# First attention: the value transposes one step later, the query projection in two halves, and the output weights split one unit-step earlier

### What is the reference?

```python
B, L, D = x.shape                       # 4, 512, 512
proj = x @ W_qkv
q, k, v = jnp.split(proj, (NQ * HD, (NQ + NKV) * HD), axis=-1)   # NQ 32, NKV 8, HD 64
q, k = rope(q), rope(k)
attn = jnp.einsum('bqhmd,bkhd->bhmqk', q, k) * sm_scale
attn = jnp.where((q_pos >= k_pos) & (q_pos < k_pos + SW), -jnp.inf, attn)
w = softmax(concatenate([attn, sink]))[..., :-1]
out = jnp.einsum('bhmqk,bkhd->bqhmd', w, v).reshape(B, L, NQ * HD)
return out @ W_out
```

### What was edited?

Three things move. The value transposes go from the late turn of step 3 to the early turn of step 4, and VectorE's reading of them (`v_split`) from the end of step 3 to the start of step 4. The projection q0, three pieces of four matmuls before (early 4, late 4, early 5), becomes two pieces of six (late 4, early 5). On GpSimd the spreading of the denominators goes ahead of two candidate computations, from step 2 to step 1; and the split of the output weights goes from steps 0 and 1 of unit b = 1 to step 7 of unit b = 0, on ScalarE and GpSimd alike.

```diff
 early_turn (TensorE)
                 if st == 4 and this:
-                    pe.wait_ge(v_done, u + 2)
-                    project("q0", b + 1, 0, 4)
+                    if before:
+                        pe.wait_ge(o_norm, 2 * u)
+                    else:
+                        pe.wait_ge(rope_in, NBLOCK * u + 4)
+                    stand(s, pe)
+                    transpose_v()
                 if st == 5 and this:
-                    project("q0", b + 1, 8, 12)
+                    project("q0", b + 1, 6, 12)
 late_turn (TensorE)
-                if st == 3 and this:
-                    if before:
-                        pe.wait_ge(o_norm, 2 * u)
-                    else:
-                        pe.wait_ge(rope_in, NBLOCK * u + 4)
-                    stand(s, pe)
-                    transpose_v()
                 if st == 4 and this:
-                    project("q0", b + 1, 4, 8)
+                    pe.wait_ge(v_done, u + 2)
+                    project("q0", b + 1, 0, 6)
 GpSimd
                         rope_rest(NBLOCK * u + 2, full)
+                    if st == 1 and before:
+                        spread_out(2 * u - 1)
+                    if st == 1 and this:
                         for i in (1, 2):
                             candidate(u, i)
                             put_candidate(b, i)
-                        if b == 1:
-                            weight_rest(3 * g + 2, raw_o, wo[0][:], wo[1][:])
-                    if st == 2 and before:
-                        spread_out(2 * u - 1)
...
                     if st == 7 and this:
                         candidate(u, 7)
                         put_candidate(b, 7)
+                        if b == 0:
+                            weight_rest(3 * g + 2, raw_o, wo[0][:], wo[1][:])
 ScalarE
-                    if st == 0 and b == 1:
+                    if st == 7 and b == 0:
                         if before:
-                            act.wait_ge(out_m, QT * (u - 1))
+                            act.wait_ge(out_m, QT * u)
                         weight_split(2 * g + 2, raw_o, wo[0][:])
 VectorE
                         add_halves(g, b, st)
+                    if st == 4 and this:
+                        v_split(u + 1, (b + 1) % 2)
                     if this if st >= 3 else before:
...
-                    if st == 3 and this:
-                        v_split(u + 1, (b + 1) % 2)
```

### Where does the old version spend its time?

How to read it: one execution, slowest core, us unless ns; L and a number is a source line. 1 busy time by engine, 2 the same in 40 slices (tenths; PEclk the granted TensorE clock), 3 DMA queues, 4 the chain that set the end, 5 groups by cost and what they waited for, 6 DMA issues and landing times. The chain is left out here.

```text
span 2722.0 us, 37511 instructions
## 1 busy us (share of the span) xinstructions
PE 2468.7 (91%) x12364; PEld 1927.8 (71%) x12364; DVE 1982.7 (73%) x3273; ACT 1567.5 (58%) x3725; POOL 1254.2 (46%) x1109
## 2 busy tenths in 40 slices
PE   4899999999999999999986899997899998799997
PEld 3677777777777777777765667775677786688886
DVE  2788888888888888888875877776576766434544
ACT  2777777777777777777763333333575664432331
POOL 2676767767677676676762210100121121345443
PEclk7999999999999999999997999998999999899999
DMA  3222222222222221222212222211422331200000
GB/s 111 63 51 59 63 55 63 51 59 64 53 63 51 59 67 51 63 51 59 67 43 105 83 74 65 69 52 62 102 62 55 70 70 24 70 24 16 15 1 31
DMA packets 109899, 157.79 MB, mean 58 GB/s; under 512 B 15120, under 2 KB 55568, under 8 KB 109200
## 3 DMA queue, kind: packets, MB, share of 16 engines
q1 hardware_dynamic: 109712, 155.47, 21.4%
HBM read 59.86 MB, written 19.01 MB: 29 GB/s over the span
## 5 line engine op out<-in xcount | busy, mean ns | idle before, releaser
L784 DVE TENSOR_REDUCE b_mx<-S 128x2 f32<-128x1024 f32 x256 | 312.6, 1221 | 88.9 <-PE S L440 87.7
L831 DVE TENSOR_TENSOR b_pT_lo<-T,b_pT_hi 128x512 fp32r<-128x512 f32 x512 | 329.6, 684 | 64.3 <-ACT b_pT_hi L708 61.4
L677 ACT ACTIVATE b_probs<-S,b_nm 128x512 f32<-128x512 f32 x512 | 350.7, 699 | 0.0
L708 ACT CAST b_pT_hi<-T 128x512 fp32r<-128x512 f32 x512 | 274.8, 588 | 42.9 <-PE T L454 39.2
L454 PE MATMUL T<-ident,b_probs 128*128 128x128 f32 x2048 | 270.6, 276 | 18.0 <-ACT b_probs L677 18.0
L454 PEld LDWEIGHTS T<-ident,b_probs 128*128 128x128 f32 x2048 | 239.3, 141 | 62.4 <-ACT b_probs L677 32.4
L471 PE MATMUL O<-b_pT_hi,b_v 128*128 128x512 f32 x512 | 213.7, 417 | 9.5 <-DVE b_pT_lo L831 9.4
L506 POOL TENSOR_TENSOR b_rope_x<-b_rope_x,b_cos 128x512 f32<-128x512 f32 (+1 forms) x98 | 161.0, 1643 | 127.5 <-DVE b_rope_s L812 127.4
L471 PE MATMUL O<-b_pT_lo,b_v 128*128 128x512 f32 x512 | 202.0, 395 | 0.0
L440 PE MATMUL S<-b_kl,b_qs 128*128 128x512 f32 x512 | 183.7, 440 | 0.0
L329 PE MATMUL M<-xT_hi,b_wq_hi 128*128 128x512 f32 x392 | 166.0, 423 | 16.4 <-POOL b_wq_lo L557 11.7
(11 more groups left out here) (255 smaller groups left out, 7182.9 us busy)
## 6 DMA issues: line engine op xcount, KB each, us to landing
b_qs<-b_rope_h SPq DMA_DIRECT2D x130, 128.0 KB, 2.3
b_qs<-b_rope_l SPq DMA_DIRECT2D x130, 128.0 KB, 2.3
d_q_raw<-in_w_ternary SPq DMA_DIRECT2D x96, 128.0 KB, 2.2
b_idx<-in_idx SPq DMA_DIRECT2D x33, 260.0 KB, 2.7
b_kh<-b_rope_h SPq DMA_DIRECT2D x66, 128.0 KB, 2.3
b_kl<-b_rope_l SPq DMA_DIRECT2D x66, 128.0 KB, 2.3
w<-b_wsel SPq DMA_DIRECT2D x32, 260.0 KB, 2.0
e_kh<-e_hi SPq DMA_DIRECT2D x64, 128.0 KB, 2.4
```

What stands on the lines that cost most here:

```text
L677: last = nc.scalar.activation(probs[:, h % 2, t, :], s.S[:, 2 * ((st - 1) % 2) + i, :], ACT.Exp, bias=nm[:, h % 2, t:t + 1], scale=SCALE, ...
L708: nc.scalar.copy(pT[0][:, i, :], s.T[:, i, :]).then_inc(t_hi, 1)
L784: nc.vector.reduce_max(mx[:, st % 2, :], s.S[:, 2 * (st % 2):2 * (st % 2) + 2, :], AX.X).then_inc(mx_done, 1)
L831: nc.vector.tensor_tensor(pT[1][:, i, :], s.T[:, i, :], pT[0][:, i, :].bitcast(F32), ALU.subtract).then_inc(t_lo, 1)
```

### What were the times without the change?

| what | value |
|---|---|
| time, median of 3 | 2719.86 us |
| profiled execution: own time / span | 2723.83 / 2722.0 us |
| granted TensorE clock, whole span | 0.967 |
| busy over the span: TensorE / VectorE / ScalarE / GpSimd | 91% / 73% / 58% / 46% |
| stretch 100 to 1425 us (first attention): TensorE busy | 1244.72 of 1325.00 us |
| same stretch: VectorE / ScalarE / GpSimd busy | 1138.96 / 980.07 / 907.58 us |
| a unit b = 1 (608.90 to 652.85 us): TensorE busy, granted clock | 41.16 of 43.95 us, 0.96 |
| a unit b = 2 (652.85 to 696.00 us): TensorE busy, granted clock | 41.09 of 43.15 us, 1.00 |

### Faster or slower?

Change in run time: -1.4%.

The kernel after takes 2681.61 us (median of 4 runs, 2679.94 to 2682.54) against 2720.18 us before (median of 4, 2717.29 to 2723.45): 38.6 us less, a ratio of 0.9857 with a 95% interval of 0.9841 to 0.9872.

What follows compares the result with a forecast made beforehand. TensorE bounds the first attention, busy 1244.72 of 1325.00 us, so its idle time of about 80 us counts. Savings 37 + 13 + 8 less a new wait of 26 give 32 us less, 2688 us, with 8 chances in 10 for 2668 to 2706.

Steps and rivals of the forecast that it cites:

- The wait for the normalisation goes: First attention, 28 units: TensorE's value transposes no longer wait for VectorE to finish normalising out of bank M, 37.0 us saved.
- The wait for the spreading goes because the weight split finds idle time on GpSimd: Eight units b = 1: the 2.35 us split moves into 4.34 us of GpSimd idle time, 13.3 us of TensorE waits go.
- The clock comes back with the pauses: Units b = 1: no fall of the granted clock after the 1.84 us pause, 1 us in each of eight, 8 us.
- A new wait for the value copy of 0.6 to 0.9 us a unit: Projection q0, behind step 4's scores, waits for VectorE's copy of the values out of M in most units, 20 to 28 us.
- The amount given back: The loss set against the gains: TensorE's new idle time at projection q0, entered in the sum as 26 us.
- The way to the other side: Early value copy delays VectorE's maximum and ScalarE's exponentials; TensorE waits twice, 1.9 us in 31 units, 2727 us; slower 0.04.

### Why was the prediction right, and where it missed?

The forecast was 2688 us, between 2668 and 2706 us, and faster; the kernel took 2681.6 us, 38.6 us less than before where 32 us had been summed. The main cause is as forecast: TensorE sets the pace in the first attention, and two of its waits, 37.0 us for VectorE's normalisation ahead of the value transposes and 13.3 us for GpSimd's spreading of the denominators, went away entirely. Only the value-transpose part of the change gave 2699.8 us, only the part on GpSimd and ScalarE 2707.7 us, against 2719.1 us before, and over the 31 unit periods of the traces (from one unit's value transposes to the next one's) the two save 22.9 and 14.7 us, together 37.6 of the 38.7 us that both save. That the sum came within 7 us of the measured time is luck in one term: a wait of 26 us that was expected did not come, and 21.6 us of the gain were given back elsewhere.

- **The wait for the normalisation goes: right.** The prediction had the value products and the next transposes fill the time. They do: in one unit the normalisation ends 1.0 us before the value transposes start, and no wait for it is left.
- **The wait for the spreading goes because the weight split finds idle time on GpSimd: right.** The wait itself also goes when only the spreading is moved ahead, but then its time comes back. With the split put back into the group's second unit, and the spreading left where the change puts it, the kernel took 2699.7 us: the split, 3.37 us long there, then delays the rotation of the keys, ScalarE waits 3.65 us, and the unit's period grows from 40.85 to 43.15 us. The gain needs the split's move; whether it needs the spreading's move as well was not tried.
- **The clock comes back with the pauses: right, undersized.** The prediction put 8 us on it, 1 us in each of the eight units b = 1. In the periods that end in those, the GpSimd and ScalarE part alone saves 13.5 us of periods; waits for the spreading fall by 13.3 us and those for the normalisation rise by 5.0 us, so 5.2 us are left to the clock. The granted clock agrees: it was 0.96 over three of those eight periods, 131 us, and 1.00 over four, the first one aside. So it fell in three units and not in eight, at about 1.7 us each. Three more falls, of 1.6 us each, followed 1.65 us pauses in units b = 3, with a granted clock of 0.74 in the 6.5 us behind one: 4.8 us that the prediction had not seen. Together about 10 us. The Trainium skill, page TensorE: Matmul & The Clock Gate, section What's actually happening, describes a gate with two levels, 1.2 and 2.4 GHz, that activity opens. The trace agrees: projection matmuls start 0.23 us apart at full clock and 0.42 us apart behind the pause.
- **A new wait for the value copy of 0.6 to 0.9 us a unit: the step that failed.** In the kernel after it is zero; in one unit the copy ends 0.23 us before it is needed. The prediction took a bit extraction of 1.54 us from one unit, and it takes 0.42 us in 31 of the 32 copies after. Before, its length was 1.53 to 1.54 us in 15 units, 0.42 us in 13 and between the two in four; the long ones had started 0.02 to 0.04 us behind a GpSimd subtraction. That the fear was sound is shown by a run with the rotation of the keys shortened by 1 us: in one unit the extraction then started 0.16 us behind a GpSimd subtraction and took 1.39 us, in 31 units TensorE waited 16.5 us for the copy, and the kernel took 2697.5 us.
- **The amount given back: nearly right, under the wrong name, and so by luck.** Waits of 50.3 us and 10 us of clock make 60.3 us, of which 38.7 us arrived, so 21.6 us came back, 0.7 us a unit; the prediction had 26 us. Two gaps hold 18.2 us of it, and the prediction had neither. The larger, 10.2 us, stands ahead of the value products of step 3 (0.22 us a unit, 0.63 us in units b = 3), where TensorE now comes to VectorE's low parts too early. The other, 8.0 us, stands ahead of the transposes of step 5 and is a wait for ScalarE's exponentials: TensorE's weight loads wait 44.5 us for them in place of 28.1 us. ScalarE is held in turn by GpSimd's rotation of the keys. With the rotation shortened that wait fell to 27.9 us, while the kernel before didn't change by the same cut (2722.4 us, ratio 1.0001): there the longer wait for the normalisation had covered it. No run turned this pause into saved time: both that removed it (the other moved one ScalarE split of 0.63 us behind the exponentials, 2706.2 us) set up a longer wait elsewhere. What the gap of step 3 is worth wasn't tried: its cause is read from the profile, and from the run with only the value-transpose part, where five units in which TensorE came there late had no such gap.
- **The way to the other side**, VectorE and ScalarE so late that TensorE waits twice and loses 1.9 us a unit, did not come about: the two gaps come to 0.6 us a unit. The runs that moved the one split and shortened the rotation lost 25 and 16 us, but by other waits than these, so they don't show how near it was.

### What carries over to other kernels?

When a unit is paced by one engine and an in-order helper's task delays it only in some units, look for a place where that helper idles and move the task there; moving only the urgent task ahead of it shifts the delay to the next one in line. Ask what a removed wait had hidden (here a third of the price, 21.6 of 60.3 us, came back, most of it in two gaps that it had covered), and count falls of the clock behind a pause as part of its price, but not behind each: here they followed four of eight pauses of 1.65 us and three of eight of 1.36 to 1.85 us, at 1.6 to 1.7 us a fall. Before costing a new dependence, read the spread of the durations on it over all units, and not one: a short VectorE operation next to GpSimd work had two lengths here, 0.42 and 1.5 us.

### What did the runs show of the hardware?

VectorE's 16-bit bit extraction on 128 x 520 takes 0.42 us alone. Beside a GpSimd subtraction on 64 x 512 it has two lengths, and a few hundredths of a microsecond decide which. Two units of the kernel before:

```profile
673.60 1.27 POOL L514 TENSOR_TENSOR b_rope_l<-b_rope_x,b_rope_h 64x512 fp32r<-64x512 f32 x1
673.62 1.54 DVE L765 TENSOR_SCALAR b_bit<-b_idx 128x520 uint16<-128x520 uint16 x1
...
715.76 0.42 DVE L765 TENSOR_SCALAR b_bit<-b_idx 128x520 uint16<-128x520 uint16 x1
715.78 1.52 POOL L514 TENSOR_TENSOR b_rope_l<-b_rope_x,b_rope_h 64x512 fp32r<-64x512 f32 x1
```

In the 15 units in which the subtraction started first, by 0.02 to 0.04 us, the extraction took 1.53 to 1.54 us and the subtraction 1.27 to 1.28 us; in the 11 in which the extraction did, by 0.01 to 0.04 us, it took 0.42 us and the subtraction 1.51 to 1.56 us. With a lead of 0.16 us for the subtraction (the shortened rotation) the extraction took 1.39 us. In the kernel after it started 0.03 us ahead of another GpSimd operation (612.13 against 612.16 us), and that one grew, from 0.77 to 1.03 us. In all these places the one that came first kept its pace and the other was stretched. The Trainium skill, GPSIMD Engine Reference, section Specifications, says that GpSimd's interfaces to SBUF are shared with VectorE and that they contend with some kinds of VectorE instruction; these runs agree, and put about 1 us on one meeting. GpSimd's weight split had two lengths as well, 2.4 us at the end of unit b = 0 and 3.36 to 3.38 us in the eight units b = 1 of the run that put it back behind the spreading (2.35 us in the kernel before); what stretched it there wasn't looked into.
